# Copying both halves of x for the split products ahead of the affine copies, and moving a wait from VectorE to TensorE

### What is the reference?

```python
def _L0_attn_ref(x, ...):
    x_res = x
    xn = _layer_norm(x, ln_sc_w, ln_sc_b)
    y = silu(xn @ fc_w + fc_b)
    s = _sconv(xn, phz_w, phz_b, lci_re, lci_im, ln_in_w, ln_in_b)   # phases, cumulative sums, layer norm
    x = s * y + x_res
    x_res = x
    xn = _layer_norm(x, ln_ffn_w, ln_ffn_b)
    return x_res + silu(xn @ fc1_w + fc1_b) @ fc2_w + fc2_b

def _L0_ffn_ref(x, ...):
    gate = sigmoid((x @ Wq.T) @ routers.T)
    leaf_prob = _leaf_probs(gate)            # tree of depth 8
    return (leaf_prob @ leaf_values) @ Wout_w.T + Wout_b

x = L0_attn_x                                # (4, 1024, 256) float32
xn = _layernorm(x, axis=-1)
return x + _L0_attn_ref(xn, ...) + _L0_ffn_ref(xn, ...)
```

### What does the change do?

ScalarE copies `xh` of both halves first and then makes `xa` of both; each `xa` now waits for VectorE's `xl` of its half. `xl` no longer waits for `xa`, and its second half stands ahead of `add_parts` on VectorE instead of behind two `hidden_low`. The sine's multiplication and the phase product wait for `xa`.

```diff
--- before.py
+++ after.py
@@ -329,6 +329,7 @@
 
             def x_affine(c, k):
                 if has(c):
+                    act.wait_ge(xl_ready, K * c + k + 1)
                     wait(act, cx_ready, c)
                     wait(act, sx_ready, c)
                     a.activation(xa[:, k, :], b_feat[:, k, :], ACT.Identity, bias=col["ln_sc_b"][:, k:k + 1],
@@ -464,9 +465,9 @@
                 if s == 0:
                     small_weight(0, slot_a[:, 0:K * D], routers_T)
                 x_high(s, 0)
+                x_high(s, 1)
                 x_affine(s, 0)
                 hidden_high(s - 3, 7)
-                x_high(s, 1)
                 x_affine(s, 1)
                 if s == 0:
                     fc1_high()
@@ -573,7 +574,6 @@
             def x_low(c, k):
                 if has(c):
                     dve.wait_ge(xh_ready, K * c + k + 1)
-                    dve.wait_ge(xa_ready, K * c + k + 1)
                     low(xl[:, k, :], b_feat[:, k, :], xh[:, k, :], xl_ready)
 
             def leaf_low(c):
@@ -619,6 +619,7 @@
             def times_sine(c):
                 if has(c):
                     dve.wait_ge(sin_ready, c + 1)
+                    dve.wait_ge(xa_ready, K * c + K)
                     v.tensor_tensor(sx[:, :, :], sin_t[:, :, :], xa[:, :, :], ALU.mult).then_inc(sx_ready, 1)
 
             def cosine_sum(c, k):
@@ -761,10 +762,10 @@
             before_all()
             for s in STEPS[1:]:
                 x_low(s, 0)
+                x_low(s, 1)
                 add_parts(s - 1)
                 hidden_low(s - 3, 6)
                 hidden_low(s - 3, 7)
-                x_low(s, 1)
                 x_sums(s + 1)
                 h_row_sums(s - 1)
                 hidden_low(s - 2, 0)
@@ -844,6 +845,7 @@
             def phase_product(c, n):
                 if has(c):
                     pe.wait_ge(xl_ready, K * c + K)
+                    pe.wait_ge(xa_ready, K * c + n + 1)
                     project(n, phz_h, phz_l).then_inc(theta_ready, 1)
 
             def y_product(c, n):
```

### What does the profiler show before the change?

The page is one execution under the profiler, slowest core; times in us unless marked ns, Lnnn a source line. Parts: engine busy times, 40 slices in busy tenths (PEclk is TensorE's granted clock), DMA queues, the critical chain, the costliest instruction groups (busy, mean ns, idle before and its releaser), DMA issues.

```text
span 379.7 us, 5893 instructions
## 1 busy us (share of the span) xinstructions
PE 341.4 (90%) x2189; PEld 307.5 (81%) x2189; DVE 299.1 (79%) x644; ACT 237.3 (62%) x389; POOL 73.4 (19%) x94
## 2 busy tenths in 40 slices
PE   3467937749999999999999999999999999999995
PEld 3356735638999889988998899889988998899894
DVE  4335699999898989898999799979998888854312
ACT  3528234775697549854985498649863975656421
POOL 3302005452220312120411131022202030120000
PEclk9999668798999999999999999999999999999999
DMA  6940100050013011401050103010301030103101
GB/s 185 267 143 2 56 0 0 1 112 0 3 55 57 0 58 46 67 1 57 6 106 0 58 1 57 0 57 1 57 0 58 0 55 2 58 0 57 55 2 55
DMA packets 15833, 17.03 MB, mean 45 GB/s; under 512 B 576, under 2 KB 15453, under 8 KB 15805
## 3 DMA queue, kind: packets, MB, share of 16 engines
q1 hardware_dynamic: 10893, 11.55, 9.3%
q0 software_dynamic: 4368, 4.59, 8.2%
q10 hardware_dynamic: 544, 0.52, 0.4%
HBM read 12.47 MB, written 4.19 MB: 44 GB/s over the span
## 4 chain that ended last, share of the span: by engine, by line
PE 82%; DVE 11%; ACT 2%; issue 2%; DMA 1%; POOL 0%; DVEq 0%; POOLq 0%
PE out_ps L818 30%; PE hid_ps L818 24%; PE slot_b L818 16%; PE slot_a L825 5%; PE slot_a L831 4%; PE slot_b L825 2%; DVE sc L609 2%; DMA x_t<-in_L_attn_x_dram 1%; DVE turns L598 1%; PE out_ps L943 1%; DVE ss L609 1%; DVE frac L604 1%; DVE cx L617 1%; DVE sx L622 1%; ACT xn_t L320 1%
## 5 line engine op out<-in xcount | busy, mean ns | idle before, releaser
L416 ACT ACTIVATE late<-hid_ps,hid_b 128x512 f32<-128x512 f32 x64 | 43.8, 684 | 50.2 <-PE hid_ps L818 42.4
L818 PE MATMUL out_ps<-fc_h,hh 128*128 128x256 f32 x256 | 73.5, 287 | 0.0
L818 PE MATMUL out_ps<-fc_h,hl 128*128 128x256 f32 x256 | 72.3, 282 | 0.0
L818 PE MATMUL out_ps<-fc_l,hh 128*128 128x256 f32 x256 | 72.0, 281 | 0.0
L571 DVE TENSOR_TENSOR hl<-late,hh 128x512 fp32r<-128x512 f32 x64 | 42.6, 682 | 19.8 <-ACT hh L421 19.8
L818 PE MATMUL hid_ps<-x2h,fc_h 128*128 128x512 f32 x128 | 52.6, 411 | 2.7 <-DVE leaf_l L756 2.7
L818 PE MATMUL hid_ps<-x2l,fc_h 128*128 128x512 f32 x128 | 51.1, 399 | 0.0
L818 PE MATMUL hid_ps<-x2h,fc_l 128*128 128x512 f32 x128 | 51.1, 399 | 0.0
L818 PEld LDWEIGHTS out_ps<-fc_h,hh 128*128 128x128 f32 x256 | 48.3, 189 | 2.4 <-DVE late L701 0.7
L818 PEld LDWEIGHTS out_ps<-fc_l,hh 128*128 128x128 f32 x256 | 48.3, 189 | 1.7
L818 PEld LDWEIGHTS out_ps<-fc_h,hl 128*128 128x128 f32 x256 | 48.2, 188 | 0.0
(11 more groups left out here) (148 smaller groups left out, 865.9 us busy)
## 6 DMA issues: line engine op xcount, KB each, us to landing
x_t<-in_L_attn_x_dram SPq DMA_DIRECT2D x8, 512.0 KB, 3.5
late<-in_L_attn_x_dram POOLq DMA_DIRECT2D x8, 512.0 KB, 6.0
out_dram<-late SPq DMA_DIRECT2D x8, 512.0 KB, 3.0
late<-in_L_attn_fc_w_dram SPq DMA_DIRECT2D x2, 1024.0 KB, 11.5
late<-in_L_attn_phz_w_dram ACTq DMA_DIRECT2D x1, 256.0 KB, 4.7
late<-in_L_attn_fc_w_dram ACTq DMA_DIRECT2D x1, 256.0 KB, 5.2
late<-in_L_ffn_Wq_dram SPq DMA_DIRECT2D x1, 256.0 KB, 5.6
late<-n_L_ffn_leaf_values_dram SPq DMA_DIRECT2D x1, 256.0 KB, 10.1
```

The costliest lines, as they stand in the source:

```text
L416: a.activation(hid[m % 2], hid_ps[:, m % 2, :], ACT.Silu, bias=hid_b[:, m:m + 1]).then_inc(hid_ready, 1)
L818: ins = t_.matmul(dst, w, m, start=start and i == 0, stop=stop and i == len(terms) - 1, skip_group_check=True)
```

### How fast was the old version?

| what | value |
|---|---|
| median of 3 runs | 381.86 us (381.36 to 383.13) |
| the profiled execution's own time | 381.46 us |
| its span | 379.7 us |
| busy: TensorE / VectorE / ScalarE / GpSimd | 341.4 / 299.1 / 237.3 / 73.4 us |
| TensorE's share in the chain that ended last | 82% |
| TensorE's longest wait for `xl` | 3.9 us, once |
| TensorE's longest wait for VectorE's `cx` (L648) | 6.8 us, once |
| VectorE's waits for `xa` ahead of `xl` | 8.9 us in 7 |

### Did it help?

The edit hardly moved the run time (+0.44%).

The changed kernel took 383.76 us (median of 18 runs, 382.31 to 386.49) against 381.80 us for the kernel before (18 runs beside it); the ratio is 1.0044, 95% interval 1.0024 to 1.0065. That is 1.7 us slower, 0.9 to 2.5 us by the interval, and clear of noise. Ratios here are formed from the fast runs and are not quotients of the medians, which lie 1.96 us apart. The profiled execution took 383.83 us, with a span of 382.0 us against 379.7 us before.

What follows compares the result with a forecast made beforehand. The prediction took TensorE to bound the kernel, so only new or removed TensorE waits count. Its terms, -1.1 + 0.6 + 1.75 = +1.25 us, gave 383.1 us, with a range of 381.2 to 384.8 us.

Steps and rivals of the forecast that it cites:

- the first chunk: At the start, with both xh first, xl and xa come sooner and the product starts about 17.5 us: 1.1 us gained.
- the second step: TensorE waits for cx from add_parts; a second xl now stands ahead of it on VectorE: 0.6 us lost.
- the steps 3 to 7: xa of half 0 waits for xl, delaying hidden_high of block 7 and TensorE's fc1 block: 0.35 us lost, five times, 1.75 us.
- The net of the first steps: First chunk and second step together: -1.1 us and +0.6 us in the sum.
- the third step: The step before s = 3: no term in the sum; TensorE was said to hardly wait from there on.
- The slower case: Steady stalls twice as long, as late hidden_high delays ScalarE's hid_ps work: 5 times 0.8 us, 385.4 us; slower had chance 0.24.
- The other case: In the steady steps xl starts sooner and the stall vanishes, so only the start counts: 381.4 us; no separate chance given.

### Why was the prediction right?

The prediction was 383.1 us, with no change beyond half a per cent as the likeliest, a range of 381.2 to 384.8 us, and a sum of three terms: -1.1 us in the first chunk, +0.6 us in the second step, +1.75 us in the steps 3 to 7. Measured were 383.76 us, 1.7 us more than before by the ratio, where +1.25 us was forecast.

**The main cause: one stall of TensorE per steady step, 0.39 us, five times, 1.95 us.** ScalarE works its list in order. In the changed list, the affine copy `xa` of half 0 waits until VectorE has subtracted `xl` of that half, and `hidden_high` of block 7, which has nothing to do with x, stands behind it. It ends 2.86 us after the step's first `xh` instead of 1.85 us. TensorE needs it to write its next fc1 block and starts that at 2.91 instead of 2.63 us. TensorE is the engine that the steady steps wait for, so nothing absorbs it: the distance of the steps went from 39.10 to 39.49 us. With that instruction moved ahead of both `xa` and all the rest of the change kept, the distance was 39.10 us and the kernel took 381.17 us. With that instruction alone moved late in the kernel before, the distance was 39.63 us and the kernel took 384.65 us. With the whole change made in the steps 3 to 7 alone it took 383.51 us, 0.6 to 1.9 us more than before by the interval. The Trainium skill says the same of the queue, in "Perfetto Trace Analysis", section "Tensor Engine Instruction (MATMUL, LD_WEIGHTS)": "ACT/DVE/GPSIMD are strict FIFO". These traces agree: `hh`, the output of `hidden_high`, starts at 123.06 us, only after the `xa` that waited 0.42 us and started at 122.38 us.

**The size of that term.** The prediction had 0.35 us per step, and 1.75 us in all; 0.39 and 1.95 us were measured. Its chain was good to 0.07 us: `xl` forecast 0.78 us behind the first `xh` and found at 0.78, `xa` 1.53 and 1.50, the end of `hh` 2.93 and 2.86. What it left out is that TensorE restarts slower: after the stall, the next matmul follows the first after 0.34 us instead of 0.23 us. The start of the first was 0.28 us late, less than the 0.35 us forecast, and the 0.11 us more than made up for it. That the term came within 0.04 us is in part luck, two misses of opposite sign.

**The gain in the first chunk, forecast 1.1 us, found 1.02 us.** The first phase product started at 17.54 instead of 18.56 us, 1.02 us earlier. With the change made in the step of the first chunk alone, the kernel took 380.63 us, ratio 0.9972 (0.9953 to 0.9990), so a gain does reach the end, 0.4 to 1.8 us of it by the interval.

**The loss in the second step, forecast 0.6 us, found 0.61 us.** From the start of the sine's product to the start of `add_parts` VectorE took 2.34 us instead of 1.73, 0.61 us more, and TensorE's transpose was waiting for it.

**The net of the first steps, forecast -0.5 us, and the third step, counted at nothing.** The prediction added its first two terms to -0.5 us and took the third step as free. The traces before and after show +0.41 us at the first `xh` of s = 3 (120.88 against 120.47 us), but single traces can't settle this. TensorE's granted clock was lower in the trace after, 0.73 against 0.83 from 24 to 54 us and 0.72 against 0.80 from 54 to 80 us, but the change is not needed for that: the kernel with the change in steps 3 to 7 alone has the same instructions as the kernel before up to s = 3, and its clock in these stretches was 0.76 and 0.68. These two kernels reach s = 3 at 120.80 and 120.47 us. The changed kernel and the one that runs the `hidden_high` of block 7 ahead of both `xa`, also the same up to s = 3, reach it at 120.88 and 119.81 us. Single traces differ by up to 1.1 us there without any cause in the program.

The timed runs say more. The kernel with the `hidden_high` of block 7 ahead of both `xa` has the whole change in the first three steps and steady steps of 39.10 us; its ratio of 0.9972 (0.9946 to 0.9998) puts the net of the first steps at a gain of 0.1 to 2.1 us. Taking the 1.95 us of the steady steps from the whole change (0.9 to 2.5 us) leaves -1.0 to +0.5 us. The forecast of -0.5 us lies in both ranges and the first is a gain throughout, so its sign is borne out and its size stays open.

The third step was not free in the trace after. VectorE's two `xl` put `add_parts` (the `cx` of line 649) 1.20 us behind the first `xl`, instead of 0.60 us, and TensorE waited 1.49 us for it:

```profile
86.05 1.28 DVE L572 TENSOR_TENSOR xl<-slot_b,xh 128x512 fp32r<-128x512 f32 x2
...
87.25 1.21 DVE L649 TENSOR_TENSOR cx<-cx,sx 128x1024 f32<-128x1024 f32 x1
...
88.51 1.09 PE L832 MATMUL slot_a<-ident,cx 128*128 128x128 f32 x8 [1.49 <-DVE cx L649]
```

In the trace before, the matmuls of the transpose did not wait there. From TensorE's restart in this step (83.83 us before, 84.00 us after) to the first `xh` of s = 3 it took 36.64 us before and 36.88 us after, although the granted clock from 80 to 121 us was 0.96 before and 1.00 after. The two orders do not differ so plainly in the other traces: with the `hidden_high` of block 7 ahead of both `xa`, and VectorE in the new order, the matmuls did not wait, and with the change in the first step alone, and VectorE in the old order here, they waited 0.88 us. What the third step costs on average stays open. The timed ratios of the parts, 1.0034 for steps 3 to 7 and 0.9972 for step 0, multiply to 1.0006, and 0.6 us for the second step would make it 1.0022; the whole change measured 1.0044 (1.0024 to 1.0065). The intervals of the parts are wide enough for this, but a part in the second and third steps of more than 0.6 us is not ruled out.

**The rivals.** The slower case, a stall of 0.8 us per step because a late `hidden_high` delays ScalarE's next work on `hid_ps`, did not come: ScalarE's next reading of `hid_ps` started 3.89 us after the step's first `xh` in both traces (124.36 - 120.47 and 124.77 - 120.88). The other case, that `xl` starts early enough to make the stall vanish, failed on VectorE's own queue: `xl` did not start until the sine's product was nearly done, at 121.66 us, although its `xh` was there before 121.5 us.

**Why the earlier xl is worth nothing in the steady steps.** With the whole change but the `hidden_high` of block 7 ahead of both `xa`, the pair of `xl` is done 2.06 us after the first `xh`, against 5.00 us before (125.47 - 120.47), and the steps are 39.10 us apart in both. TensorE hadn't waited for `xl` in these steps, so it had nothing to win.

### What carries over to other kernels?

Before a wait is added to an instruction of an in-order engine, look at what stands behind it in that engine's list and who waits for that; here the instruction that paid was one of another stage, with 0.78 us of room (122.32 to 123.10 us) against a delay of 1.01 us. On a saturated TensorE look for new waits alone, take the room of each from the trace of the kernel before (end of the instruction to start of the one that needs it), and multiply what exceeds it by the steps. That is a lower bound: here the delay exceeded the room by 0.23 us, TensorE started 0.28 us late, and each step was 0.39 us longer. An order that pays only where the pipeline fills can be used there alone: with the change in the first step alone the kernel was 0.1 to 0.5% faster, and from s = 3 to the last output it took 254.75 us, as before.

### What did the runs show of the hardware?

A stall costs TensorE more than the late start. In each steady step with a late `hh`, the matmul that ends the stall takes 0.50 instead of 0.40 us and the next one starts 0.34 instead of 0.23 us after it, 0.11 us on top of a start that is 0.28 us late. The weight load ahead of that matmul, which before the change started 0.12 us earlier than it (122.98 and 123.10 us), starts together with it after the change (both at 123.79 us); that this is the reason is not shown.

TensorE's clock differs between traces in which the same instructions have run. The first phase product, here in the changed kernel with the `hidden_high` of block 7 ahead of both `xa`:

```profile
17.91 0.39 PE L819 MATMUL slot_b<-xl,phz_h 128*128 128x512 f32 x1
18.14 0.50 PE L819 MATMUL slot_b<-xh,phz_l 128*128 128x512 f32 x1
18.44 0.63 PE L819 MATMUL slot_b<-xh,phz_h 128*128 128x512 f32 x1
18.87 0.63 PE L819 MATMUL slot_b<-xl,phz_h 128*128 128x512 f32 x1
```

and in the changed kernel:

```profile
18.10 0.63 PE L819 MATMUL slot_b<-xl,phz_h 128*128 128x512 f32 x1
18.53 0.63 PE L819 MATMUL slot_b<-xh,phz_l 128*128 128x512 f32 x1
...
20.95 0.39 PE L819 MATMUL slot_b<-xh,phz_l 128*128 128x512 f32 x1
21.18 0.40 PE L819 MATMUL slot_b<-xh,phz_h 128*128 128x512 f32 x1
```

In the first trace the matmuls at 17.91 and 18.14 us are 0.23 us apart and those from 18.44 us on 0.43 us apart; the granted clock from 18.4 to 20.6 us was 0.50, the lower of the two levels (1.2 GHz against 2.4 GHz). In the second they are 0.43 us apart at first and 0.23 us from 20.95 us on. The profile puts the granted clock of this second trace at 1.00 from 18.4 to 20.6 us, although the matmuls are as far apart there as at 0.50 in the first; so early in a trace the spacing of the matmuls is the safer reading. The Trainium skill calls the number of slow matmuls "run-variable" in "TensorE: Matmul & The Clock Gate", section "Part 1: The HAM clock gate (the "warmup" mystery)", and these two traces agree. It is why a gain of 1 us in the first steps needs timed runs, while the 0.39 us in the steady steps, where the granted clock was 1.00, can be read from one trace.
